# The expert stage's state product moved from VectorE to GpSimd, and the work there cut into chunks of two states

### What does this kernel compute?

```python
def _L0_ffn_ref(hidden_states, gate_w, w1, b1, w2, b2):
    ...
    h = jax.nn.gelu(jnp.einsum('nd,kdf->knf', x, w1s) + b1s[:, None, :])
    y = jnp.einsum('knf,kfd->knd', h, w2s) + b2s[:, None, :]
    out = jnp.einsum('nk,knd->nd', rw, y)
...
def _L1_xattn_ref(...):
    ...
    def step(state, inp):
        d, b, c, u = inp
        dA = jnp.exp(d[..., None] * A)
        state = state * dA + (d * u)[..., None] * b[:, None, :]
        y = jnp.einsum('bdn,bn->bd', state, c)
        return (state, y)
```

### Which lines change?

The product with C of the expert stage goes from VectorE to GpSimd. The chunks have two states (1024 columns) and not four. VectorE's product with B is written to two banks of PSUM, and the scan reads it there. GpSimd starts the product of chunk m when VectorE has ended the last instruction ahead of scan m+1 that reads two operands from SBUF. The bias b2 is added two tiles a unit, and not eight at the start of an expert. The up-projection has two PSUM banks and not four.

```diff
-    dA = sb("dA", [P, 2, CH, L])
-    st = sb("st", [P, 2, CH, L])
+    sc = sb("sc", [P, 16 * L])
...
+    dA1 = v(sc, 0, ND1 * NS * L, "p (s n t) -> p s n t", s=ND1, n=NS)
+    b2b = v(sc, ND1 * NS * L, 2 * L, "p (s t) -> p s t", s=2)
+    h1 = v(sc, (ND1 + 1) * NS * L, NH1 * NS * L, "p (s n t) -> p s n t", s=NH1, n=NS)
...
+    BANK_DOWN, BANK_Y, BANK_BX = 2, 5, 6
+    bx1 = v(ps, 512 * BANK_BX, NS * L, "p (n t) -> p n t", n=NS)
+    PAIRED, SUM_LAG = (), 2
...
-            pe.wait_ge(p_ready[c % 2], m // 2 + 1 + CR_TWO)
-            for n in range(CH):
+            pe.wait_ge(c1_done, m + 1)
+            for n in range(1 if c in PAIRED else NS):
                 for t in range(TT):
-                    last = mm(bank[7][:, t * P:t * P + P], st[:, c % 2, n, t * P:t * P + P], ident[:, :],
+                    last = mm(bk[:, t * P:t * P + P], h1[:, m % NH1, n, t * P:t * P + P], ident[:, :],
                               is_transpose=True, start=False, stop=True, skip_group_check=True)
-            last.then_inc(st_free[c % 2], 1)
+            last.then_inc(sum1_done, 1)
+        def sums_after(p):
+            if p % 2 and p // 2 - SUM_LAG + NCH * w >= 0:
+                sum_chunk(p // 2 - SUM_LAG + NCH * w)
...
-                            pe.wait_ge(h_full, 8 * w + 4 * g + f - 4 + 1 + CR_HID)
+                            n = FT * g + f
+                            pe.wait_ge(h_full, 8 * w + n - 2 + 1 + CR_HID)
                             for kd in range(KD):
-                                last = mm3(bank[f][:, :], [w1g[:, a, kd, f * P:f * P + P] for a in range(2)],
+                                last = mm3(bank[n % 2][:, :], [w1g[:, a, kd, f * P:f * P + P] for a in range(2)],
                                            [xT[:, a, kd, g * L:g * L + L] for a in range(2)], kd == 0, kd == KD - 1)
                             last.then_inc(up_done, 1)
-                            if g == 0 and f == 1 and w:
-                                sum_chunk(4 * w - 1)
-                            if g == 1 and f == 2:
-                                sum_chunk(4 * w)
+                            sums_after(n)
...
+        def exps(m):
+            u, c = m // NCH, m % NCH
             if c == 0:
-                act.wait_ge(pt_in1[et % 2], 16 * (2 * b + et // 2) + 16)
-            act.wait_ge(dA_free[s], m + CR_ONE)
-            exp4(s, pt[:, et % 2, 1, 1:], 1, et, c).then_inc(dA_ready[s], 1)
+                act.wait_ge(pt_in1[u % 2], 16 * (u // 2) + 16)
+            if m >= ND1:
+                act.wait_ge(scan1_done, m - ND1 + 1)
+            for n in range(NS):
+                last = A(dA1[:, m % ND1, n, 1:], pt[:, u % 2, 1, 1:], ACT.Exp, scale=negA[1][:, u % ET, NS * c + n:NS * c + n + 1])
+            last.then_inc(dA1_done, 1)
...
+        def b_times(m):
+            u, c = m // NCH, m % NCH
             if c == 0:
-                dve.wait_ge(q1_ready, ET * b + et + 1)
-            if et == 0:
-                dve.wait_ge(bc_in[c], 32 * b + 32)
-            dve.wait_ge(st_free[s], m + CR_ST)
-            V.tensor_tensor(st[:, s], pt[:, et % 2, 2:3, :].to_broadcast([P, CH, L]), bc[:, 0, CH * c:CH * c + CH, :],
-                            ALU.mult).then_inc(bx_ready[s], 1)
+                dve.wait_ge(q1_ready, u + 1)
+            if u % ET == 0:
+                dve.wait_ge(bc_in[c // 2], 32 * (u // ET) + 32)
+            if m:
+                dve.wait_ge(scan1_done, m)
+            V.tensor_tensor(bx1, pt[:, u % 2, 2:3, :].to_broadcast([P, NS, L]), bc[:, 0, NS * c:NS * c + NS, :], ALU.mult).then_inc(bx1_done, 1)
+        def scan(m):
+            dve.wait_ge(dA1_done, m + 1)
+            dve.wait_ge(bx1_done, m + 1)
+            if m >= NH1:
+                dve.wait_ge(sum1_done, m - NH1 + 1)
+            V.tensor_tensor_scan(flat(h1[:, m % NH1]), flat(dA1[:, m % ND1]), flat(bx1), 0.0, ALU.mult, ALU.add).then_inc(scan1_done, 1)
...
+                    for c in range(NCH):
+                        m = NCH * w + c
+                        b_times(m)
+                        if c < FT:
+                            if c == 0:
+                                lo_weights(w2_hi, w + 1, w2g, w2_lo)
+                            if c in (1, 3):
+                                add_b2(w, 2 * k + c // 2)
+                            for f in ((2 * c - 1, 2 * c) if c else (0,)):
+                                lo_hidden(w, f // FT, f % FT)
+                        if c == FT:
+                            dve.wait_ge(b2_used, 2 * w + 2)
+                            lo_hidden(w, 1, FT - 1)
+                            lo_weights(w1_hi, w + 2, w1g, w1_lo)
+                        scan(m)
+                        if c >= FT:
+                            evac(w, 2 * (c - FT))
+                            if c < NCH - 1:
+                                evac(w, 2 * (c - FT) + 1)
+                    evac(w, 2 * FT - 1)
...
+        def q1(u):
             gp.wait_ge(pt_in1[u % 2], 16 * (u // 2) + 16)
             G.tensor_tensor(pt[:, u % 2, 2, :], pt[:, u % 2, 1, :], pt[:, u % 2, 0, :], ALU.mult).then_inc(q1_ready, 1)
+        def after_operands(m):
+            w, c = m // NCH, m % NCH
+            if m == STEPS:
+                return
+            if c < FT:
+                gp.wait_ge(hid_lo, NCH * w + 2 * c + 1 + CR_TWO)
+            elif c == FT:
+                gp.wait_ge(w1_lo, w + 2 + CR_ONE)
+            else:
+                gp.wait_ge(bx1_done, m + 1)
+        def times_c1(m):
+            u, c = m // NCH, m % NCH
+            if u % ET == 0:
+                gp.wait_ge(bc_in[c // 2], 32 * (u // ET) + 32)
+            gp.wait_ge(scan1_done, m + 1)
+            after_operands(m + 1)
+            h = h1[:, m % NH1, :, :]
+            ins = G.tensor_tensor(h, h, bc[:, 1, NS * c:NS * c + NS, :], ALU.mult)
+            if c in PAIRED:
+                own.link(ins)
+                ins = G.tensor_tensor(h1[:, m % NH1, 0, :], h1[:, m % NH1, 0, :], h1[:, m % NH1, 1, :], ALU.add)
+            ins.then_inc(c1_done, 1)
+        q1(0)
+        for m in range(STEPS):
+            times_c1(m)
+            if m % NCH == 4 and m // NCH + 1 < NB * ET:
+                q1(m // NCH + 1)
```

More of the change, by code:

```diff
@@ L24 @@
 ND, NH = 3, 4
+ND1, NH1 = 4, 3
 KC = DC // P
@@ L131, in build @@
     diagB = v(bcf, DS * L, DS * L, "p (n k t) -> p n k t", n=DS, k=TT)
[L132 to L135, removed]
+    dA0 = v(sc, 0, ND * NS * L, "p (s n t) -> p s n t", s=ND, n=NS)
+    h_in = sc[:, 3072:3584]
+    h_f32 = sc[:, 3584:4096]
     h_f16 = h_f32.bitcast(F16).rearrange("p (a d) -> p a d", a=2)
-    h0 = st[:, :, :, :].rearrange("p s n t -> p (s n t)").rearrange("p (s n t) -> p s n t", s=NH, n=NS)
+    h0 = v(sc, 4096, NH * NS * L, "p (s n t) -> p s n t", s=NH, n=NS)
+    st = v(sc, 4096, 2 * TT * L, "p (s n t) -> p s n t", s=2, n=TT)
+    dA1 = v(sc, 0, ND1 * NS * L, "p (s n t) -> p s n t", s=ND1, n=NS)
+    b2b = v(sc, ND1 * NS * L, 2 * L, "p (s t) -> p s t", s=2)
+    h1 = v(sc, (ND1 + 1) * NS * L, NH1 * NS * L, "p (s n t) -> p s n t", s=NH1, n=NS)
     ptf = pt[:, :, :, :].rearrange("p s a t -> p (s a t)")
@@ L218, in build @@
     bc_in = [sem(f"bc_in{c}") for c in range(NC)]
[L219 to L223, removed]
+    dA1_done, bx1_done, scan1_done, c1_done, sum1_done = (sem(n) for n in ("dA1_done", "bx1_done", "scan1_done", "c1_done", "sum1_done"))
+    dA1_zero = sem("dA1_zero")
     diag_ready = sem("diag_ready")
@@ L241, in build @@
     out_sem = sem("out_sem")
-    CR_BANK, CR_ONE, CR_TWO, CR_ST, CR_UP, CR_HID, CR_DOWN, CR_EV = ET, 1, 2, 1, 2 * FT, FT, 2 * TT, 3 * TT
+    CR_BANK, CR_ONE, CR_TWO, CR_UP, CR_HID, CR_DOWN, CR_EV = ET, 1, 2, 2 * FT, FT, 2 * TT, 3 * TT
     opening = [(up_done, CR_UP), (h_full, CR_HID), (hid_lo, CR_TWO), (w1_lo, CR_ONE), (w2_lo, CR_ONE), (cw_lo, CR_ONE),
-               (down_done, CR_DOWN), (evac_done, CR_EV), (b2_used, CR_ONE), (g_z, CR_BANK), (g_added, CR_ONE), (g_xT, CR_BANK),
+               (down_done, CR_DOWN), (evac_done, CR_EV), (g_z, CR_BANK), (g_added, CR_ONE), (g_xT, CR_BANK),
                (c_up, CR_UP), (c_full, CR_TWO), (c_lo, CR_TWO), (c_down, CR_DOWN), (c_evac, CR_EV)]
-    opening += [(s, n) for g, n in ((dA_free, CR_ONE), (p_ready, CR_TWO), (st_free, CR_ST)) for s in g]
     G_Y, G_X, G_BANK = FT, FT, 7
@@ L439, in unit_load @@
             if n >= 2:
-                sp.wait_ge(st_free[1], 2 * (n - 2) + 2 + CR_ST)
+                sp.wait_ge(sum1_done, NCH * (n - 1))
             sp.dma_start(pt[:, et % 2, 0:2], d["prep1"][b, 0:2, et].rearrange("a p t -> p a t")).then_inc(pt_in1[et % 2], 16)
@@ L448, in bc_load @@
         def bc_load(b, c):
-            sp.wait_ge(p_ready[c % 2], 8 * (b - 1) + 2 * (ET - 1) + c // 2 + 1 + CR_TWO)
+            if b:
+                sp.wait_ge(c1_done, NCH * (ET * b - 1) + 2 * c + 2)
             for a in range(2):
@@ L487, in _ @@
                 sp.wait_ge(hid_lo, 32 * j + CR_TWO)
+                if j >= 2:
+                    sp.wait_ge(b2_used, 2 * NG * (j - 1))
```

(51 more changed lines are left out.)

20 lines of the change are left out of this document (1 added, 19 removed).

### What does the profiler show before the change?

How to read it: one execution, slowest core, us unless ns; L and a number is a source line. 1 busy time by engine, 2 the same in 40 slices (tenths; PEclk the granted TensorE clock), 3 DMA queues, 4 the chain that set the end, 5 groups by cost and what they waited for, 6 DMA issues and landing times.

```text
span 2129.1 us, 26428 instructions
## 1 busy us (share of the span) xinstructions
PE 1910.1 (90%) x10514; PEld 1147.9 (54%) x10514; DVE 1551.5 (73%) x1321; ACT 1054.3 (50%) x1428; POOL 504.0 (24%) x222
## 2 busy tenths in 40 slices
PE   3998997998887699989998999999946999999999
PEld 1777776777686355545554555455523444444444
DVE  3777866866865799999999999999975545433333
ACT  3786686685774355545554555455523223312222
POOL 1689578468583000010000000100000000000000
PEclk8999998999997799999999999999967999999999
DMA  4113214214112811151125111511122111121111
GB/s 162 63 48 133 86 43 159 93 36 151 61 36 65 330 55 55 56 217 55 55 97 215 55 55 50 222 55 55 45 84 79 60 42 38 59 99 60 60 59 39
DMA packets 92574, 185.69 MB, mean 87 GB/s; under 512 B 10994, under 2 KB 27634, under 8 KB 88370
## 3 DMA queue, kind: packets, MB, share of 16 engines
q1 hardware_dynamic: 92466, 184.20, 24.8%
HBM read 152.32 MB, written 31.85 MB: 87 GB/s over the span
## 4 chain that ended last, share of the span: by engine, by line
PE 39%; DVE 39%; issue 7%; ACT 7%; POOL 5%; DMA 2%; SPq 1%; DVEq 0%; ACTq 0%; POOLq 0%
PE ps L755 25%; DVE st L1494 12%; DVE st L1509 6%; DVE st L1500 6%; PE ps L650 5%; DVE st L1343 3%; POOL st L1686 3%; DVE pool L1528 2%; PE ps L670 2%; DVE x_sb L1536 2%; DVE pool L1515 2%; PE ps L576 1%; ACT pool L1173 1%; POOL bc L1677 1%; ACT dA L1023 1%
## 5 line engine op out<-in xcount | busy, mean ns | idle before, releaser
L755 PE MATMUL ps<-pool 128*128 128x512 f16 x3840 | 849.5, 380 | 47.5 <-DVE x_sb L1536 21.9
L755 PEld LDWEIGHTS ps<-pool 128*128 128x128 f16 x3840 | 374.6, 98 | 495.0 <-DVE x_sb L1536 31.1
L1686 POOL TENSOR_TENSOR st<-st,bc 128x1024 f32<-128x1024 f32 x128 | 315.9, 2472 | 173.2 <-DVE st L1343 172.8
L1343 DVE TENSOR_TENSOR_SCAN st<-dA,ps 128x1024 f32<-128x1024 f32 x128 | 291.5, 2280 | 83.5 <-PE ps L670 72.8
L650 PEld LDWEIGHTS ps<-bc,x_sb 128*128 128x128 f32 x2048 | 260.2, 203 | 65.8 <-issue 48.0
L1494 DVE TENSOR_TENSOR_SCAN st<-dA,st 128x2048 f32<-128x2048 f32 x64 | 283.5, 4430 | 1.7
L650 PE MATMUL ps<-bc,x_sb 128*128 128x128 f32 x2048 | 271.8, 289 | 10.3 <-DVE st L1343 9.1
L1141 ACT ACTIVATE dA<-pt,negA 128x511 f32<-128x511 f32 x256 | 161.8, 709 | 194.0 <-DVE st L1494 182.1
L1737 POOL TENSOR_TENSOR pt<-pt 128x512 f32<-128x512 f32 x16 | 49.0, 3065 | 766.4 <-DMA pt<-prep 766.4
L1023 ACT ACTIVATE dA<-x_sb,negA 128x511 f32<-128x511 f32 x256 | 170.0, 713 | 82.6 <-DVE st L1343 82.2
L1162 ACT ACTIVATE pool<-ps,b1s 128x512 f32<-128x512 f32 x128 | 87.7, 686 | 190.1 <-DVE pool L1528 176.8
(11 more groups left out here) (143 smaller groups left out, 2006.8 us busy)
## 6 DMA issues: line engine op xcount, KB each, us to landing
pool<-in_w SPq DMA_DIRECT2D x33, 1024.0 KB, 5.4
bc<-bc SPq DMA_DIRECT2D x32, 1024.0 KB, 10.2
bc<-bc SPq DMA_DIRECT2D x32, 512.0 KB, 4.3
pool<-in_W1T SPq DMA_DIRECT2D x9, 1024.0 KB, 7.7
bc<-in_W3T SPq DMA_DIRECT2D x9, 1024.0 KB, 9.9
pt<-prep SPq DMA_DIRECT2D x16, 512.0 KB, 6.2
pool<-w2h SPq DMA_DIRECT2D x16, 512.0 KB, 4.8
pool<-in_inw SPq DMA_DIRECT2D x8, 512.0 KB, 3.8
```

Of the source, the lines that this page charges most:

```text
L755: ins = mm(out, wt[a], tok[b], start=(first and m == 0), stop=(last_k and m == 2))
L1343: V.tensor_tensor_scan(flat(h0[:, m % NH]), flat(dA0[:, m % ND]), ps[:, o:o + 2 * L], 0.0, ALU.mult, ALU.add).then_inc(scan_done, 1)
L1686: G.tensor_tensor(h0[:, m % NH, :, :], h0[:, m % NH, :, :], cb0[:, NS * c:NS * c + NS, :], ALU.mult).then_inc(c_done, 1)
```

### How fast was the old version?

| what | us |
|---|---|
| time, median of 3 runs | 2134.64 (2130.68 to 2134.91) |
| time of the profiled execution | 2130.89 |
| its span in the profile | 2129.1 |
| busy in the span: TensorE | 1910.1 |
| busy in the span: VectorE | 1551.5 |
| busy in the span: ScalarE | 1054.3 |
| busy in the span: GpSimd | 504.0 |

### Faster or slower?

The edit saved 2.6% of the run time.

The changed kernel took 2077.49 us, the median of 4 runs (2077.09 to 2079.87), where the kernel before took 2132.66 us beside it (2130.56 to 2134.91). The ratio is 0.9743, with a 95% interval of 0.9727 to 0.9760: 55 us faster. The profiled span went from 2129.1 to 2076.1 us, 53.0 us less.

The account below looks back on a forecast made before the run. VectorE was taken to bound the expert stage, and TensorE after the change. TensorE's 46.6 us of idle time less 14 us remaining gave a gain of about 33 us, so 2102 us, range 2088 to 2120.

Parts of the forecast that it names:

- TensorE as the next bound: Expert stage: VectorE falls to about 674 us of work, under TensorE's 793, so TensorE sets the pace.
- The collision of GpSimd and VectorE: Expert stage: each GpSimd product runs into VectorE's next instruction, 0.3 us for each of 128, 38 us.
- way to the other side: GpSimd holds VectorE off for each whole product: VectorE needs 990 us, time about 2285 us; chance of slower 0.05.
- the B product, forecast near its 146.0 us: VectorE's product with B in the expert stage, halved and doubled in number, was to stay near 146.0 us.
- The gain of 33 us: Whole kernel: TensorE's 46.6 us of idle time less 14 us that remain, about 33 us won.
- the 14 us: TensorE idle time expected to remain at a unit's first down-projections, behind weight split and scan, and at the stage's end.
- the ceiling: TensorE's 46.6 us of idle time in the expert stage as the most to win, its own work unchanged.

### Why was the prediction right in its direction and wrong in its size?

The main cause of the gain is the load of VectorE. It set the pace of the expert stage; with the C product gone to GpSimd it was busy for 707 us of a stage of 804 us, and TensorE, which had waited 48.7 us in the stage, waited 6.4 us. Two runs show it from both sides. With the product with C put back on VectorE and all else as changed, the kernel took 2152.13 us against 2077.49. With the product left out of the kernel before, in its old order, it took 2070.95 us against 2132.99 beside it. That second run also has a shorter way from a scan to its sum on TensorE. This is not what gains: the changed kernel, in which the sum waits for a product on GpSimd, won 55 us all the same. Nor is it the later place of the sums, which the kernel with the product back on VectorE has too.

**TensorE as the next bound: right.** The forecast was that TensorE would set the pace. It was busy for 765.00 of 765 us, and with 256 of its transposes saved by additions on GpSimd the kernel took 2053.47 us, 24 us less.

**The collision of GpSimd and VectorE: seen, avoided by the change, and oversized.** The forecast priced it at 0.3 us for each of 128 products, 38 us of VectorE. With the products left out, the B product took 1228 ns and not 1295, so it was 67 ns each, 9 us in all. Neither price lay on the path: the time was 2078.15 us without the products. That the price is this low is the work of the extra wait and of the PSUM operand. Without the wait the kernel took 2197.87 us, and with the B product in SBUF 2186.90 us, both slower than the kernel before. The forecast's way to the other side, in which GpSimd holds VectorE up for the whole of each product, is what these two kernels do in part. Another term was too small: the B product, forecast near its 146.0 us, took 157.2 us in halves with the products left out, and 165.7 us beside them. The Trainium skill, GPSIMD Engine Reference, section Specifications, says that GpSimd shares its SBUF interfaces with VectorE, with contention for instructions that have two SBUF inputs; the traces agree, with a B product of 2.32 us that became due during a GpSimd product in the kernel without the extra wait, and 1.22 us in the changed kernel.

**The gain of 33 us: too small, in two steps.** The forecast took 46.6 us of idle time on TensorE as all that could be won, and kept 14 us of it back.

The first step that failed is the 14 us. They were to remain at the first down-projections of a unit, behind a weight split and a scan, and at the stage's end. None did: between 735 and 1500 us TensorE was idle for 0.00 us, in the changed kernel and in the old order with the product left out, and from there it ran without a wait to the stage's last matmul. Those waits belonged to an engine that was behind all the time; with about a tenth of its time free, VectorE came to each place before TensorE did. What remained, 6.4 us, lies at the start of the stage and is new: the up-projections have two PSUM banks, and the third must wait for the first hidden tile, which ScalarE makes behind a weight split. This start is also why the old order without the product is 7 us faster than the new one without it (2070.95 and 2078.15 us). In the old order TensorE waited 1.5 us in the stage and was busy for 791.5 us; in the new one it waited 6.7 us and was busy for 793.3 us, with a granted clock of 0.77 and not 0.92 from 711 to 735 us.

The second step that failed is the ceiling. The window ended ahead of the stage's end and left 2.1 us of waits out (48.7 and not 46.6). More weighty, it took TensorE's busy time as the work that it had to do. The same 4224 matmuls were busy for 804.67 us before and 793.73 us after. From 735 to 1500 us one took 189.4 ns before (723.65 over 3820) and 186.6 ns after (765.00 over 4099). A wait costs busy time too, as the kernel before shows:

```profile
969.90 4.45 PE L755 MATMUL ps<-pool 128*128 128x512 f16 x12 [2.21 <-DVE x_sb L1536]
...
1126.01 2.76 PE L755 MATMUL ps<-pool 128*128 128x512 f16 x12 [1.62 <-DVE x_sb L1536]
...
1130.36 7.93 PE L755 MATMUL ps<-pool 128*128 128x512 f16 x36
...
1140.70 5.34 PE L755 MATMUL ps<-pool 128*128 128x512 f16 x24
...
1562.08 3.68 PE L775 MATMUL ps<-ident,st 128*128 128x128 f32 x16 [5.79 <-DVE st L1500]
```

12 matmuls behind a wait take 2.76 us, while 24 without a break take 5.34 and 36 take 7.93, so each break adds about 0.17 us to what is called busy. TensorE waited 43 times inside the stage before and once after, so the breaks are, as an estimate, 7 of the 10.9 us. The clock makes about 2 more. Before, three groups were slow: the stage's first 48 matmuls (13.37 us, where 48 took 10.52 later; the granted clock was 0.50 from 711 to 716 us), 12 behind a wait of 2.21 us (4.45 us, at a granted clock of 0.66 from 970 to 975 us) and the last 16 transposes (3.68 us, where 16 took 1.91), 6.3 us too long in all. After, only the first two groups were (7.57 us for 24 and 12.62 for 48), 4.3 us too long. The last 2 us of the 10.9 stay open.

The Trainium skill, Perfetto Trace Analysis, section Identifying the Most-Contended Engine, says that matmul busy time is no good measure of the distance to the limit. The traces agree that it isn't, though the page's reason is that pipelined instructions look smaller, and here the waits made them look larger.

The sum closes: 42.3 us of waits and 10.9 us of busy time make 53.2 us, and the spans differ by 53.0. Against the 33 us, 7.6 us come from the waits that did not stay (14 less 6.4), 2.1 from the window's end and 10.9 from busy time.

**What the forecast did not ask: whether the new arrangement gains anything by itself.** Not with the product right behind each scan on VectorE, the one place that was tried for it. The finer chunks cost VectorE 36 us (three groups of 612 us against 576), and the kernel with them and the product still on VectorE is 20 us slower than before (2152.13 us). With the bias b2 added in one piece, the changed kernel took 2081.21 us, as much as in pieces within the intervals. The arrangement is there to make the move possible: scans with one operand in SBUF, and a product that fits beside them.

### What carries over to other kernels?

When one engine sets the pace and the next is 95% busy, the idle time of the next one is not the most that relief can bring: take its rate from a stretch where it runs without a break, and multiply. Here small waits spread over a stage were signs of the engine that is behind, and they went together once it had a tenth of its time free. The product could go to GpSimd at no cost because each of its instructions was laid beside VectorE instructions with at most one SBUF operand, by a wait and by an operand in PSUM; without either of the two the same move lost 55 to 66 us against the kernel before.

### What did the runs show of the hardware that was not expected?

GpSimd's two-operand product and a VectorE instruction with two SBUF operands took turns by whole instructions, and the first to start kept its pace. In the kernel without the extra wait, a product that started 0.04 us behind a B product of 1.23 us took 3.40 us and not 2.36; a B product that was due 1.14 us into a product ended 1.09 us behind its end. A row of the kernel before, which the forecast read as the two disturbing each other, fits the same: VectorE's instruction of 0.68 us that took 1.69 us was due 0.73 us into a GpSimd product of 1.88 us and ended 0.54 us behind its end. VectorE's scan with an operand in PSUM took 2283 ns beside the products and 2281 ns with the products on VectorE.

TensorE often came back slower behind a wait, though not each time. In the kernel with the C product on VectorE, 12 matmuls behind a wait of 4.70 us took 4.24 us, where 12 behind a wait of 2.03 us took 2.76, and its granted clock was 0.97 to 0.99 in the stretches of 100 us between 800 and 1500 us, where the changed kernel's was 1.00. In the kernel before, three waits were of 2.21 us: behind one of them 12 matmuls took 4.45 us, behind the other two 2.76.
